# Moving one-hot work between VectorE, GpSimd and ScalarE in a graph network's adjacency build

## The edit

GpSimd now makes the second block of one-hot columns of every step (`hot_j1`), by comparison with a column that it first copies, four steps at a time, into `col_now`. VectorE keeps the first block and makes one of the four one-hot keys of two steps, by comparison with a bf16 copy of the row of indices; ScalarE makes the other three. `ends_fold` is made for eight steps at once. Apart from the build, the row of node tiles is no longer stored in five column-wise DMAs before it: TensorE transposes it in the first pass, ScalarE evicts it and one DMA stores it.

```diff
@@ -70,6 +70,11 @@
     assert (C2 - 1) // PART <= MORE
     PARTS = BLOCKS + MORE
     AT_ONCE = 8
+
+    BUILD = 24
+
+    COLS_AT = 4
+    assert BUILD % (2 * COLS_AT) == 0
     KT = PARTS * DG // P
     assert KT * P == PARTS * DG
 
...
@@ -251,14 +255,18 @@
             come, done, tiles_read, tiles_same, all_ones = (turn_tmp[:, n, :] for n in range(5))
 
             rdeg_rows = s_h2[0:T, 0:P]
+            tile_i = s_h2[0:SB, P:P + P // 2].bitcast(I16)
 
 
             with ExitStack() as late:
-                ends_fold = sb("ends_fold", [P, 4, FOLD], F32R, scope=late)
-                hot_j = sb("hot_j", [P, 4, 2, J], BF16, scope=late)
+                ends_fold = sb("ends_fold", [P, BUILD, FOLD], F32R, scope=late)
+                hot_j = sb("hot_j", [P, 4, J], BF16, scope=late)
+                hot_j1 = sb("hot_j1", [P, 2 * COLS_AT, J], BF16, scope=late)
                 hot_key = sb("hot_key", [P, 4, 2, 2, P], BF16, scope=late)
                 staged = sb("staged", [P, AT_ONCE, J], F32R, scope=late)
-                key_sq = sb("key_sq", [P, 3, 2, 2, P], scope=late)
+                key_sq = sb("key_sq", [P, 3, 3, P], scope=late)
+                iota_k = sb("iota_k", [P, P], BF16, scope=late)
+                col_now = sb("col_now", [P, BUILD], scope=late)
 
 
         with ExitStack() as scope:
...
@@ -615,7 +625,6 @@
             step(K - 1, False)
 
 
-        BUILD = 24
         assert BUILD % AT_ONCE == 0 and BUILD % 6 == 0 and MEETS % 2 == 0 and (T - 1) * BUILD <= MEETS <= T * BUILD
 
         def by_meets(eng, turn, static=1):
@@ -718,9 +727,6 @@
             tile_in(1)
             sp.wait_ge(*ev("x_copied", 16))
             sp.wait_ge(*ev("pad_rows", 16))
-            sp.wait_ge(*ev("tile_i", 1))
-            for s in range(SB):
-                sp.dma_start(tile_row_dram[s:s + 1, :].rearrange("o p -> p o"), tile_i[:, s:s + 1]).then_inc(sem("tile_out"), 16)
             sp.wait_ge(*ev("step_rows", 48))
             sp.wait_ge(*ev("parts_zero", 16))
             def table_in(p, b, f=0, l=GT):
@@ -800,8 +806,11 @@
                 if c == SLABS_BY - 1:
                     for r in range(AT_ONCE):
                         sp.wait_ge(*ev(f"staged_out{r}", 16 * len(range(r, MEETS, AT_ONCE))))
+                if c == 4:
+                    sp.wait_ge(*ev("steps_i", 1))
+                    sp.dma_start(tile_row_dram, tile_i).then_inc(sem("tile_out"), 16)
                 if c == 7:
-                    sp.wait_ge(*ev("tile_out", 16 * SB))
+                    sp.wait_ge(*ev("tile_out", 16))
                     sp.dma_start(tile_row, tile_row_dram.rearrange("s p -> (s p)").unsqueeze(0)).then_inc(sem("tile_row"), 16)
                 if c == 9:
                     sp.wait_ge(*ev("tile_row", 16))
@@ -938,16 +947,34 @@
             for a, to in enumerate((keep_all, ends_all)):
                 nc.gpsimd.dma_start(to[:], steps_dram[a:a + 1, 0:ROWS3].broadcast_to([P, ROWS3])).then_inc(sem("step_rows"), 16)
 
+            def columns(t, s):
+
+
+                nc.gpsimd.tensor_tensor(col_now[:, s % BUILD:s % BUILD + COLS_AT], ones[:, 0:COLS_AT], edge_col[:, 1, bass.ds(t * BUILD + s, COLS_AT)],
+                                        ALU.mult).then_inc(sem("col_now"), 1)
 
             def build(t, steps):
                 for s in range(steps):
-                    if not isinstance(t, int) or t * BUILD + s >= 4:
-                        pool.wait_ge(*ev("degrees", t * BUILD + (s - 3)))
-                    nc.gpsimd.tensor_tensor(ends_fold[:, s % 4, :], fold[:], ends_all[:, bass.ds(t * BUILD + s, 1)].broadcast_to([P, FOLD]),
-                                            ALU.mult).then_inc(sem("ends_fold"), 1)
+                    n, static = t * BUILD + s, isinstance(t, int)
+                    if s % AT_ONCE == 0:
+
+                        if not static or t > 0:
+                            pool.wait_ge(*ev("degrees", t * BUILD + (s + AT_ONCE - BUILD)))
+                        nc.gpsimd.tensor_tensor(ends_fold[:, s:s + AT_ONCE, :], fold[:].unsqueeze(1).broadcast_to([P, AT_ONCE, FOLD]),
+                                                ends_all[:, bass.ds(n, AT_ONCE)].unsqueeze(2).broadcast_to([P, AT_ONCE, FOLD]),
+                                                ALU.mult).then_inc(sem("ends_fold"), 1)
+                    if s % COLS_AT == 0:
+
+                        if not static or n >= 2 * COLS_AT:
+                            pool.wait_ge(*ev("meet_mm", t * BUILD + (s - COLS_AT)))
+                        pool.wait_ge(*ev("col_now", t * (BUILD // COLS_AT) + (s // COLS_AT + 1)))
+                        columns(t, s + COLS_AT)
+
+                    nc.gpsimd.tensor_scalar(hot_j1[:, s % (2 * COLS_AT), :], iota_j[:], col_now[:, s:s + 1], None, op0=ALU.is_equal).then_inc(sem("hot_j1"), 1)
 
             pool.wait_ge(*ev("tables_done", 1))
             pool.wait_ge(*ev("step_rows", 48))
+            columns(0, 0)
             by_meets(pool, build)
 
             def tile_rows(ap, t):
...
@@ -1397,9 +1425,13 @@
                     last.then_inc(sem("rows2_T"), 1)
 
 
+            def tiles_T(t):
+                nc.tensor.transpose(psum[0:SB, 7, 0:P], tile_base[:], ident[:]).then_inc(sem("steps_T"), 1)
+
             def edges_T(n):
                 def f(t):
                     a, s0, count = EDGE_BATCHES[n]
+                    pe.wait_ge(*ev("steps_i", 1))
                     pe.wait_ge(*ev("edge_f", a + 1))
                     if n > 0:
                         pe.wait_ge(*ev("edge_T_read", n))
@@ -1420,22 +1452,23 @@
                 for s in range(steps):
                     n, static = t * BUILD + s, isinstance(t, int)
                     beside(in_stages, t, s)
-                    pe.wait_ge(*ev("hot_j", t * (2 * BUILD) + (2 * s + 2)))
+                    pe.wait_ge(*ev("hot_j0", t * BUILD + (s + 1)))
+                    pe.wait_ge(*ev("hot_j1", t * BUILD + (s + 1)))
                     pe.wait_ge(*ev("hot_key", t * (BUILD // 2) + (s // 2 + 1)))
                     if not static or n >= 4:
                         pe.wait_ge(*ev("staged", t * BUILD + (s - 3)))
                     for h in range(2):
-                        last = nc.tensor.matmul(psum[:, s % 4, 0:J], hot_key[:, s // 2 % 4, s % 2, h, :], hot_j[:, s % 4, h, :], start=(h == 0), stop=(h == 1))
+                        last = nc.tensor.matmul(psum[:, s % 4, 0:J], hot_key[:, s // 2 % 4, s % 2, h, :], (hot_j[:, s % 4, :], hot_j1[:, s % (2 * COLS_AT), :])[h], start=(h == 0), stop=(h == 1))
                     last.then_inc(sem("meet_mm"), 1)
                     if not static or n >= 2:
                         degrees(t, s - 2)
 
             def degrees(t, s):
 
-                pe.wait_ge(*ev("ends_fold", t * BUILD + (s + 1)))
+                pe.wait_ge(*ev("ends_fold", t * (BUILD // AT_ONCE) + (s // AT_ONCE + 1)))
                 pe.wait_ge(*ev("staged", t * BUILD + (s + 1)))
                 static = isinstance(t, int)
-                nc.tensor.matmul(psum[0:FOLD, BANK_DEG, 0:J], ends_fold[:, s % 4, :], staged[:, s % AT_ONCE, :],
+                nc.tensor.matmul(psum[0:FOLD, BANK_DEG, 0:J], ends_fold[:, s % BUILD, :], staged[:, s % AT_ONCE, :],
                                  start=static and t * BUILD + s == 0, stop=static and t * BUILD + s == MEETS - 1).then_inc(sem("degrees"), 1)
 
             pe.wait_ge(*ev("rows2_T_read", 4))
@@ -1665,10 +1698,10 @@
 
             def key_squares(t, m):
 
-                for s in range(2 * m, 2 * m + 2):
-                    for h in range(2):
-                        last = nc.scalar.activation(key_sq[:, m % 3, s % 2, h, :], iota_row[:], ACT.Square,
-                                                    bias=edge_key[:, h, bass.ds(t * BUILD + s, 1)], scale=-1.0)
+
+                for e in range(3):
+                    last = nc.scalar.activation(key_sq[:, m % 3, e, :], iota_row[:], ACT.Square,
+                                                bias=edge_key[:, e % 2, bass.ds(t * BUILD + (2 * m + e // 2), 1)], scale=-1.0)
                 last.then_inc(sem("key_sq"), 1)
 
             def build(t, steps):
@@ -1683,8 +1716,8 @@
                     act.wait_ge(*ev("key_sq", t * (BUILD // 2) + (m + 1)))
                     if not static or n >= 4:
                         act.wait_ge(*ev("meet_mm", t * BUILD + (2 * m - 6)))
-                    nc.scalar.activation(hot_key[:, m % 4, :, :, :], key_sq[:, m % 3, :, :, :], ACT.Relu, bias=ones[:, 0:1],
-                                         scale=-2.0).then_inc(sem("hot_key"), 1)
+                    nc.scalar.activation(hot_key[:, m % 4, :, :, :].rearrange("p s h c -> p (s h) c")[:, 0:3, :], key_sq[:, m % 3, :, :], ACT.Relu,
+                                         bias=ones[:, 0:1], scale=-2.0).then_inc(sem("hot_key"), 1)
 
             act.wait_ge(*ev("tables_done", 1))
             act.wait_ge(*ev("in_params", 16 * NLOADS["in"]))
...
@@ -2194,7 +2229,6 @@
```

(21 more changed lines are left out.)

## The computation

```python
edge_index = jnp.stack([src, dst])
h = jnp.maximum(_layernorm(x, axis=-1), 0.0)
x = x + _L0_gnn_ref(h, ..., edge_index)      # three layers of mean aggregation
h = jnp.maximum(_layernorm(x, axis=-1), 0.0)
x = x + _L1_gnn_ref(h, edge_index, ...)      # attention, 8 heads, batch norm
h = jnp.maximum(_layernorm(x, axis=-1), 0.0)
x = x + _L2_gnn_ref(h, edge_index, ...)      # two layers of mean aggregation
h = jnp.maximum(_layernorm(x, axis=-1), 0.0)
x = x + _L3_gnn_ref(h, src, dst, edge_type_2, ...)
...
# in L0, and in L2 likewise with rows and columns as its edge index gives them:
deg = jnp.maximum(segment_sum(ones, dst), 1.0)[:, None]
agg = segment_sum(h[src], dst) / deg
```

## Where the time went without the edit

| | |
|---|---|
| time, median of 3 | 7944.13 us (7944.08 to 7959.94) |
| the profiled execution's own time | 7946.4 us |
| its span | 7944.5 us |
| mean granted TensorE clock | 0.909 |
| busy over the whole span | PE 84%, PEld 62%, DVE 46%, ACT 30%, POOL 30% |
| first accumulation of the build (DVE L2270) | 75.7 us |
| start of the degrees' evaluation (DVE L2280) | 1335.78 us |

### One profiled run, no edit

How to read it: one execution, slowest core, us unless ns; L and a number is a source line. 1 busy time by engine, 2 the same in 40 slices (tenths; PEclk the granted TensorE clock), 3 DMA queues, 4 the chain that set the end, 5 groups by cost and what they waited for, 6 DMA issues and landing times. The chain is left out here.

```text
span 7944.5 us, 128459 instructions
## 1 busy us (share of the span) xinstructions
PE 6648.6 (84%) x29549; PEld 4926.9 (62%) x29550; DVE 3691.3 (46%) x10882; ACT 2422.8 (30%) x6715; POOL 2421.8 (30%) x3600
## 2 busy tenths in 40 slices
PE   5888888999999999987777776799999986677776
PEld 2333334788788877765555554587878864555555
DVE  8999997111111122236666667322323333444444
ACT  6999996000000011111111112222323331222222
POOL 2222222000100111136666663100111105666664
PEclk9999999999999999987777777899999997888888
DMA  6555558878877977753333333988977763333332
GB/s 182 209 211 208 212 210 290 288 278 302 316 276 275 339 270 255 248 175 86 85 84 86 85 85 102 326 288 290 348 273 246 245 209 104 99 100 102 100 100 75
DMA packets 669856, 1601.12 MB, mean 202 GB/s; under 512 B 78653, under 2 KB 307983, under 8 KB 669599
## 3 DMA queue, kind: packets, MB, share of 16 engines
q1 hardware_dynamic: 544127, 1232.09, 43.9%
q0 software_dynamic: 125488, 365.75, 15.3%
HBM read 1208.17 MB, written 390.27 MB: 201 GB/s over the span
## 5 line engine op out<-in xcount | busy, mean ns | idle before, releaser
L1313 PE MATMUL psum<-X,slab 128*128 128x512 f32 x12495 | 3101.9, 402 | 87.6 <-DMA slab<-adj 42.7
L1313 PEld LDWEIGHTS psum<-X,slab 128*128 128x128 f32 x12495 | 2342.9, 190 | 619.7 <-DVE g_x L2293 94.8
L2443 DVE TENSOR_TENSOR acc<-acc,psum 128x264 f32 (+1 forms) x1660 | 704.8, 425 | 1025.4 <-PE psum L1583 283.5
L1670 ACT ACTIVATE key_sq<-iota_row,edge_key 128x128 f32<-128x128 f32 x2348 | 743.3, 389 | 2.2 <-DVE staged L2249 2.2
L1428 PE MATMUL psum<-hot_j,hot_key 128*128 128x392 bf16 x2348 | 590.2, 333 | 161.7 <-DVE hot_j L2257 117.4
L2270 DVE SCALAR_TENSOR_TENSOR staged<-staged,keep_all,psum 128x392 fp32r<-128x392 f32 x1174 | 710.0, 605 | 18.9 <-DMA adj<-staged 14.5
L979 POOL DMA_DIRECT2D table<-s_tab x147 | 80.1, 545 | 1898.4 <-DVE s_tab L2044 1898.4
L2257 DVE TENSOR_SCALAR hot_j<-iota_j,edge_col 128x392 bf16<-128x392 bf16 x2348 | 626.6, 303 | 0.0
L2044 DVE TENSOR_TENSOR s_tab<-psum,s_tab 128x256 fp32r<-128x256 f32 x196 | 82.4, 420 | 1141.8 <-ACT s_tab L1627 1141.8
L946 POOL TENSOR_TENSOR ends_fold<-fold,ends_all 128x16 fp32r<-128x16 f32 x1174 | 255.6, 218 | 1016.2 <-PE psum L1438 997.8
L1474 PE MATMUL psum<-dst_tab,onehot_t 128*128 x1660 | 286.5, 301 | 300.4 <-ACT onehot_t L1784 237.1
(11 more groups left out here) (411 smaller groups left out, 8648.7 us busy)
## 6 DMA issues: line engine op xcount, KB each, us to landing
slab<-adj SPq DMA_DIRECT2D x385, 1344.0 KB, 6.7
slab<-adj SPq DMA_DIRECT2D x315, 896.0 KB, 6.0
adj<-staged SPq DMA_DIRECT2D x1174, 196.0 KB, 1.9
X<-table SPq DMA_DIRECT2D x33, 1792.0 KB, 12.8
table<-s_tab POOLq DMA_DIRECT2D x147, 256.0 KB, 3.1
g_own<-own_dram POOLq DMA_DIRECT2D x35, 896.0 KB, 8.0
own_dram<-s_out POOLq DMA_DIRECT2D x147, 128.0 KB, 5.2
acc<-zero_rows SPq DMA_DIRECT2D x2, 6600.0 KB, 26.8
```

The costliest lines, as they stand in the source:

```text
L1313: last = nc.tensor.matmul(sums_of(j), slab[:, slab_at(c), u, j * P:(j + 1) * P], X[:, x_at(p, d), :], start=(d == 0), stop=(d == KT - 1))
L1670: last = nc.scalar.activation(key_sq[:, m % 3, s % 2, h, :], iota_row[:], ACT.Square, bias=edge_key[:, h, bass.ds(t * BUILD + s, 1)], scal ...
L2443: V.tensor_tensor(a, a, psum[:, bank, 0:w], ALU.add).then_inc(sem("summed"), 1)
```

## A guess before measuring

VectorE paced the build: 1.063 - 0.267 + 0.10 = 0.90 us a step, plus 0.06 for interference, 0.96; 1174 x 0.10, about 117 us saved, 7827 us. Predicted 7830 us, 8 in 10 between 7745 and 8060.

## Measured

Slower: a run takes 4.2% more time than it did.

The changed kernel takes 8281.17 us (median of 8 runs, 8255.34 to 8292.45) against 7944.1 us before: ratio 1.0417, 95% interval 1.0404 to 1.043, slower by about 337 us. The prediction was 7830 us.

The account below looks back on a forecast made before the run.

Parts of the forecast that it names:

- That VectorE set the pace before, and that the move takes a comparison of 0.267 us off it: Build: VectorE, 200.00 of 200 us busy, sets the pace at 1.063 us a step; one of its two 0.267 us comparisons leaves.
- What the key costs VectorE: Build: a 128-wide comparison every second step, estimated at 0.20 us, adds 0.10 us a step to VectorE.
- What the comparison costs GpSimd: Build: GpSimd's 392-column comparison takes about 0.6 us, from half the slope of its two-input operations.
- the halving: GpSimd's comparison reads one input instead of two, so half of 2.2 ns a column: about 0.6 us, not 1.05.
- the step that GpSimd would need 0.7 us and fit under VectorE's 0.90: Build: GpSimd has 0.7 us a step, under VectorE's remaining 0.90 us, if it runs freely beside VectorE.
- The 0.1 us for the column copies and the batched `ends_fold`: Build: GpSimd's batched ends_fold and column copies add some 0.1 us a step to its comparison.
- The unhalved slope: GpSimd's two-input operations cost 2.2 ns a column; at that slope 392 columns take 1.05 us.
- The strongest rival in the prediction: Build: GpSimd's 0.8 us comparison cannot overlap VectorE's; step 1.27 us, about 8180 us in all; chance of slower 0.32.
- What the two engines cost each other: Build: 0.06 us a step allowed for GpSimd and VectorE getting in each other's way.
- The row of node tiles: Outside the build: the changed storing of the node tiles' row was given no microseconds.

## Looking back

### Why the prediction was wrong

**The main cause.** GpSimd's comparison of 128x392 takes 1.257 us (median; minimum 1.251), and GpSimd must make one in each of the 1174 steps. With its column copies and `ends_fold` that is 1.36 us of work a step, where a step took 1.06 us before. GpSimd is 200.00 of 200 us busy in the build, the build ends at 1658.1 us and not at 1335.8, and the whole kernel takes 8281 us against 7944. With that comparison put back on VectorE (and the copies that served it gone) the kernel was 1.2% slower than before, not 4.2%; with half of it put back, 1.5%.

**That VectorE set the pace before, and that the move takes a comparison of 0.267 us off it.** Right. VectorE was 100% busy, and is 82% busy after the change even though GpSimd's work stretches its remaining comparison from 303 to 410 ns.

**What the key costs VectorE.** Forecast 0.10 us a step. With the second columns back on VectorE and the key left there, a step took 1.140 us, 0.08 more than before: the right size, if the key is all that remains of the change there, which no run separated. While GpSimd sets the pace it costs nothing to speak of: with the key back on ScalarE the kernel stood at 1.041 times the time before, against 1.0417.

**What the comparison costs GpSimd: here the prediction failed.** It read 2.2 ns a column off two-input operations (218 ns at 16 columns, 747 at 256), and then halved the slope because the comparison reads one tensor and a column: 0.6 us. No row of the trace before supported the halving. Measured were 1.25 us. So the step that GpSimd would need 0.7 us and fit under VectorE's 0.90 failed: it needed 1.36 us. The 0.1 us for the column copies and the batched `ends_fold` was right, (37.6 + 36.9) / 743 us. From runs at 196 and 392 columns (minima 762 and 1251 ns) the one-tensor instruction costs 273 ns and 2.49 ns a column, worked out from these two widths: more per column than the two-input ones had, not half. The unhalved slope, 1.05 us, stood in the prediction as well and would already have put GpSimd at 1.15 us a step, over the old 1.06: slower by 1174 x 0.09, about 100 us, still less than a third of the loss. Multiplying in place of comparing (1.265 us median) and a float32 row in place of bf16 (1.262) changed nothing. Why a column costs 2.49 ns stays open.

The Trainium skill, "GPSIMD Engine Reference", section "Performance versus the Vector engine", gives about 2.6 cycles an element for a two-input addition; at 1.2 GHz that is an estimate of 2.2 ns. The trace before agrees: its two-input operations, a multiplication at 16 columns and an addition at 256, lie 2.2 ns a column apart.

**The rival told the side but not the mechanism.** The strongest rival in the prediction took 0.8 us for GpSimd's comparison and put the rest of a slower step down to GpSimd and VectorE excluding each other, for 8180 us. The comparison alone takes 1.26 us, and exclusion plays next to no part in the loss: with VectorE's comparisons cut to two columns GpSimd's had the same 1.257 us median, a mean of 1261 for 1279 ns, and the build was 21 us shorter, of 322 lost. That its 8180 us lies on the side of the 8281 measured is luck.

**What the two engines cost each other.** The forecast allowed 0.06 us a step. On GpSimd, which sets the pace of the changed kernel, 0.018 showed. On VectorE it is more, and would have counted had GpSimd been as fast as forecast: with half of the second comparison on each engine VectorE set the pace, and its comparisons were stretched by some 0.10 us a step, an estimate from their means (346 and 325 ns at 392 and 196 columns) over 304 ns for the 392-wide one without GpSimd's comparisons and 264 ns, its median in the same run, for the 196-wide one.

**The row of node tiles.** The forecast gave it nothing. No run put it back alone. At the start of the first pass it shows no cost: the last cast that depends on it (VectorE's `left_row`) began 39.7 us after the end of the build before (1375.44 - 1335.78) and 39.6 after the change (1697.72 - 1658.14). Whether it has a part in the 22 us by which the time behind the build differs stays open.

### What to carry to other kernels

Before work moves to an engine that looks idle (GpSimd was 20% busy here), price the very form of instruction on that engine, at its width. Here the duration on VectorE, 0.30 us, and the slope of another form both misled, and even that slope unhalved gave 1.05 us for 1.25; 0.27 us taken off the full engine became 1.25 us on the other. Compare the new sum of that engine per step with the old step, by the pessimistic end of what rows bound; if the pessimistic end is over the old step, the change can lose more than it can win. When a kernel with an engine at 100% loses time, look first for the engine that is at 100% now, and for the minimum and median of its instruction, which tell a cost from a wait.

### What the runs showed of the hardware

GpSimd's comparison of one tensor with a column took 1.251 us at least at 128x392 and 0.762 at 128x196. At 128x392 a multiplication (1.253) and a float32 row (1.252) took the same. VectorE's comparison of 128x392 took 0.303 us.

VectorE's comparisons run beside a busy GpSimd, though not freely. The changed kernel in order of time, at 1000 us (start, length, engine, line; x4 is four in a row, some 1.24 us each):

```profile
1000.42 4.97 POOL L973 TENSOR_SCALAR hot_j<-iota_j,col_now 128x392 bf16<-128x392 bf16 x4
1000.48 0.57 DVE L2293 TENSOR_SCALAR hot_key<-iota_k,edge_key 128x128 bf16<-128x128 bf16 x1
...
1002.07 0.31 DVE L2294 TENSOR_SCALAR hot_j<-iota_j,edge_col 128x392 bf16<-128x392 bf16 x1
```

The comparison at 1002.07 has its undisturbed 0.31 us in the middle of one of GpSimd's; the one at 1000.48, begun with one of GpSimd's, takes 0.57 us where the shortest of its group take 0.22. On average VectorE's 392-wide comparison grew from 303 to 410 ns. When it begins decides: over the whole build the 155 that began within 0.1 us of the start of one of GpSimd's took 0.62 us in the median, the 353 that began 0.4 to 0.6 us after it 0.31. The Trainium skill, "SBUF — State Buffer", in its practical consequences, states that a VectorE instruction in a two-port mode and a GpSimd one exclude each other for the whole of the instruction. No run shows in which mode these comparisons ran; if it is a two-port one, the trace does not agree. The delays of VectorE fit a shared resource; full exclusion does not fit: GpSimd's 1.36 us and VectorE's comparisons would add up to over 1.6 us a step, and the step is 1.35, beside the undisturbed comparison at 1002.07. The measurement decides.

TensorE's granted clock was lower where it worked less. Before, it was 1.00 in 600 to 800 us, the 2.4 GHz level, with TensorE 166 us busy; in the changed kernel it was 0.83, between that and the 1.2 GHz level, with 138 us busy and waits for GpSimd between the products. The degrees' product went from a mean of 346 to 570 ns in 300 to 1300 us. It cost nothing here, as GpSimd never waited (0.0 us idle before its groups); with the second columns back on VectorE the clock was 0.96 again in 600 to 800 us.
